# Zero products on TensorE between small matrix products, and activation tables called up at chosen places

## The edit

Six `warm` steps are put between the folds of image 0 and ahead of its first `up`. Each is a product of 128 x 128 zeros with 256 columns of zeros into PSUM bank 2, which holds nothing then. On ScalarE two activations over one column are added: a Sqrt (`ts`) behind the first drain of the convolutions, and a Gelu (`tg`) ahead of the first Gelu. The compiler loads a table ahead of the first activation that needs it. The zeros are the tile of the first Gelu's output, cleared at the start and not yet written.

```diff
 PE_ORDER
-    outer.0.0 project.1.2 fold.0.0 fold.0.1 fold.0.2 fold.0.3 up.0.0 up.0.1 outer.1.0 up.0.2 down.0.1 down.0.0
-    outer.1.1 outer.1.2 outer.1.3 fold.1.0 up.0.3 fold.1.1 fold.1.2 down.0.3 fold.1.3 down.0.2 up.1.0 up.1.1 down.1.0
+    outer.0.0 project.1.2 fold.0.0 warm.0.256 fold.0.1 warm.1.256 warm.2.256 fold.0.2 warm.3.256 fold.0.3 warm.4.256
+    warm.5.256 up.0.0 up.0.1 outer.1.0 up.0.2 down.0.1 down.0.0 outer.1.1 outer.1.2 outer.1.3 fold.1.0 up.0.3 fold.1.1
...
 ACT_ORDER
-    relu_t.0.0.4 relu_t.0.0.3 drain.0.0.1.0.2 drain.0.0.1.0.0 drain.0.0.1.1.0 drain.0.0.1.0.1 drain.0.0.1.1.1
+    relu_t.0.0.4 relu_t.0.0.3 drain.0.0.1.0.2 ts drain.0.0.1.0.0 drain.0.0.1.1.0 drain.0.0.1.0.1 drain.0.0.1.1.1
...
-    root.0.0 relu_x.1.3 squares.1.0 relu_x.1.2 squares.1.3 root.1.1 squares.1.2 root.1.0 root.1.3 root.1.2 gelu.0.0
+    root.0.0 relu_x.1.3 squares.1.0 relu_x.1.2 squares.1.3 root.1.1 squares.1.2 root.1.0 root.1.3 root.1.2 tg gelu.0.0
...
+        spare = sb("spare", [P, 2])
...
-                if kind == "w1_high":
+                if kind == "ts":
+                    act.wait_ge(constants, 4)
+                    nc.scalar.activation(spare[:, 0:1], ln_eps[:, :], ACT.Sqrt)
+                elif kind == "tg":
+                    nc.scalar.activation(spare[:, 1:2], ln_eps[:, :], ACT.Gelu)
+                elif kind == "w1_high":
...
-                if kind == "conv":
+                if kind == "warm":
+                    wait_free(pe, LAST_USER[SMALL_BANK[1]])
+                    mm(ps[:, SMALL_BANK[1], 0:step[2]], zeros[:, 0:P], zeros[:, 0:step[2]], start=True, stop=True)
+                elif kind == "conv":
```

More of the change, by code:

```diff
@@ L93 @@
     prod.1.2.1.1.1 project.0.0 project.1.1 prod.1.2.1.1.2 outer.0.3 project.1.0 project.1.3 outer.0.2 outer.0.1
-    outer.0.0 project.1.2 fold.0.0 fold.0.1 fold.0.2 fold.0.3 up.0.0 up.0.1 outer.1.0 up.0.2 down.0.1 down.0.0
-    outer.1.1 outer.1.2 outer.1.3 fold.1.0 up.0.3 fold.1.1 fold.1.2 down.0.3 fold.1.3 down.0.2 up.1.0 up.1.1 down.1.0
-    down.1.1 up.1.3 up.1.2 down.1.3 down.1.2
+    outer.0.0 project.1.2 fold.0.0 warm.0.256 fold.0.1 warm.1.256 warm.2.256 fold.0.2 warm.3.256 fold.0.3 warm.4.256
+    warm.5.256 up.0.0 up.0.1 outer.1.0 up.0.2 down.0.1 down.0.0 outer.1.1 outer.1.2 outer.1.3 fold.1.0 up.0.3 fold.1.1
+    fold.1.2 down.0.3 fold.1.3 down.0.2 up.1.0 up.1.1 down.1.0 down.1.1 up.1.3 up.1.2 down.1.3 down.1.2
 """)
```

## What the kernel has to compute

```python
for _ in range(3):
    t = relu(conv(x, w1) + b1)
    x = x + (conv(t, w2) + b2) / 3
x = relu(x)
qkv = einsum('oc,bchw->bhwo', qkv_w, x)        # 8 heads of 8 channels
k, v = ln(k, kln_w, kln_b), ln(v, vln_w, vln_b)
kv = einsum('bhnd,bhne->bhde', k, v) / N
o = einsum('bhnd,bhde->bhne', q, kv)
u = gelu(einsum('oc,bchw->bohw', o1_w, o + x))
out = gelu(einsum('oc,bchw->bohw', o2_w, u) + x)
```

## The kernel as it stood

| what | value |
|---|---|
| time, median of 3 runs | 200.53 us (199.8 to 200.91) |
| profiled execution: time, span of its slowest core | 201.01 us, 199.3 us (core 5) |
| spans and mean clock of cores 0 to 7 | 197.9, 198.4, 198.0, 198.1, 196.9, 199.3, 198.2, 198.6 us; clock 0.983 on cores 1, 5 and 7, 0.991 on the others |
| busy on core 5 | TensorE 189.4 us (95%), VectorE 172.6 us (87%), ScalarE 95.2 us (48%) |
| chain that ended last, by engine | TensorE 79%, ScalarE 7%, VectorE 6%, DMA 4% |
| core 5, 160 to 165 us | TensorE 4.88, VectorE 5.00, ScalarE 4.97 us busy of 5 |
| TensorE idle ahead of folds 1, 2, 3 and the first up of image 0 | 0.31, 0.80, 0.53, 0.99 us |
| activation table loads on ScalarE | 3 of 1.28 us: at the start, ahead of the first root (149.19 us), ahead of the first Gelu (174.79 us) |
| ScalarE idle ahead of the drain at 29.99 us | 1.20 us |

### Its profile

The page is one execution under the profiler, slowest core; times in us unless marked ns, Lnnn a source line. Parts: engine busy times, 40 slices in busy tenths (PEclk is TensorE's granted clock), DMA queues, the critical chain, the costliest instruction groups (busy, mean ns, idle before and its releaser), DMA issues.

```text
span 199.3 us, 3019 instructions; the slowest of 8 cores (196.9 to 199.3 us)
## 1 busy us (share of the span) xinstructions
PE 189.4 (95%) x1008; PEld 152.1 (76%) x1008; DVE 172.6 (87%) x360; ACT 95.2 (48%) x171; POOL 9.6 (5%) x78
## 2 busy tenths in 40 slices
PE   6999999999999999999999999999999898499993
PEld 3479988888889999888887889988888777345430
DVE  0399998999999999899999999799999899993540
ACT  2430323663452222266423263504299999953263
POOL 7000100000000000001000000200000000000000
PEclk9999999999999999999999999999999999959999
DMA  5980000000000000000000000000000000000243
GB/s 116 234 295 6 5 2 0 0 0 0 3 2 0 0 3 2 0 0 0 0 0 3 0 2 0 0 3 0 0 2 3 0 0 5 0 0 30 91 158 146
DMA packets 2607, 5.53 MB, mean 28 GB/s; under 512 B 288, under 2 KB 288, under 8 KB 2592
## 3 DMA queue, kind: packets, MB, share of 16 engines
q1 hardware_dynamic: 2448, 5.07, 8.0%
q10 hardware_dynamic: 144, 0.27, 0.7%
HBM read 3.25 MB, written 2.10 MB: 27 GB/s over the span
## 4 chain that ended last, share of the span: by engine, by line
PE 79%; ACT 7%; DVE 6%; DMA 4%; issue 2%; ACTq 0%; DVEq 0%
PE ps L964 42%; PE ps L939 24%; PE ps L1035 5%; PE ps L1041 4%; DMA xs<-in_x 4%; PE ps L927 2%; DVE std L821 2%; PE ps L1007 1%; ACT squares L604 1%; ACT x_stage L588 1%; ACT ps L574 1%; DVE ts L837 1%; ACT kv_more L598 1%; ACT L611 1%; DVE scale L834 1%
## 5 line engine op out<-in xcount | busy, mean ns | idle before, releaser
L964 PE MATMUL ps<-planes,w_planes 128*128 128x256 f32 (+1 forms) x432 | 97.6, 382 | 0.6 <-ACT ps L557 0.6
L964 PEld LDWEIGHTS ps<-planes,w_planes 128*128 128x128 f32 x432 | 80.2, 188 | 15.5 <-issue 1.8
L529 ACT ACTIVATE ts<-ps,first_w 128x429 f32<-128x429 f32 (+1 forms) x15 | 8.9, 614 | 27.7 <-PE ps L939 27.7
L939 PE MATMUL ps<-x_high,w_high 128*128 128x430 f32 (+1 forms) x84 | 19.7, 369 | 0.0
L540 ACT ACTIVATE m<-ps 128x528 f32<-128x528 f32 x18 | 11.0, 610 | 16.9 <-PE ps L964 16.9
L939 PE MATMUL ps<-x_high,w_low 128*128 128x430 f32 (+1 forms) x84 | 18.5, 355 | 0.0
L939 PE MATMUL ps<-x_low,w_high 128*128 128x430 f32 (+1 forms) x84 | 18.4, 354 | 0.0
L939 PEld LDWEIGHTS ps<-x_high,w_high 128*128 128x128 f32 x84 | 15.7, 188 | 1.3 <-issue 0.6
L939 PEld LDWEIGHTS ps<-x_high,w_low 128*128 128x128 f32 x84 | 15.7, 188 | 0.5
L939 PEld LDWEIGHTS ps<-x_low,w_high 128*128 128x128 f32 x84 | 15.7, 188 | 0.5
L721 DVE TENSOR_TENSOR stepped<-ts 128x1056 f32<-128x1056 f32 x12 | 15.0, 1249 | 0.0
(11 more groups left out here) (126 smaller groups left out, 263.7 us busy)
## 6 DMA issues: line engine op xcount, KB each, us to landing
out<-x_stage SPq DMA_DIRECT2D x8, 256.0 KB, 2.3
xs<-in_x SPq DMA_DIRECT2D x7, 264.0 KB, 8.2
rest_w<-in_rest_in SPq DMA_DIRECT2D x1, 672.0 KB, 8.9
first_w<-in_first_in SPq DMA_DIRECT2D x1, 385.0 KB, 6.6
xs<-in_x ACTq DMA_DIRECT2D x1, 264.0 KB, 7.0
```

What stands on the lines that cost most here:

```text
L529: nc.scalar.activation(ts[i][:, 1 + first:1 + end, :].rearrange("p r s -> p (r s)"), ps[:, CONV_BANK["conv", s, i, c], 0:(end - first) * P ...
L939: last = mm(ps[:, CONV_BANK[step], 0:count], w1_part[w][:, r, slot, :], x_part[x][i][:, at:at + count], start=n == 0, stop=n == len(terms) ...
L964: last = mm(to, w_planes[k][:, plane, P * slot:P * (slot + 1)], tile[:, :, at:at + width], start=slot == 0 and not adds, stop=slot == 1, s ...
```

## Measured

Faster: a run takes 1.2% less time than it did.

| | before | changed |
|---|---|---|
| time, median | 200.72 us (199.8 to 201.03, 4 runs) | 198.29 us (198.09 to 198.58, 4 runs) |
| ratio | | 0.9881, 95% interval 0.9853 to 0.9908 |
| profiled execution: time, span of its slowest core | 201.01 us, 199.3 us (core 5) | 198.17 us, 196.4 us (core 1) |

The account below looks back on a forecast made before the run. TensorE at the lower clock was taken to set the end of the stretch behind image 0's folds, with VectorE's last normalisation limiting the gain. Sum: 200.5 - 2.5 + 0.2 - 0.4 = 197.8 us, range 196.8 to 199.2 us.

Parts of the forecast that it names:

- The clock's worth: Behind the folds of image 0: TensorE's clock holds at full, ending image 1's last outer product 2.5 us earlier.
- What sets the end of this stage: Last outer product of image 1: waits for VectorE's last normalisation, ending 180.86 us, so not all of 3.3 us arrives.
- The third of these terms: The up after the next outer product, behind image 0's folds: gives back 0.9 us at full clock.
- The delay of the folds: Folds of image 0: zero products, 2.7 us against 2.6 us of idle gaps, may delay them by about 0.2 us.
- The mis-sized term: Zero products between the folds of image 0: each half of a 512-column product, 1.88/4, about 0.45 us.
- The Sqrt table: ScalarE's 1.28 us load moves from 149 us to idle at 28 us; VectorE's 0.76 us wait bounds it; gain 0.4 us.
- The one-column Gelu: Gelu load on ScalarE: stays where it is; its one-column activation costs 0.2 us, off the path.
- two small terms: Folds of image 0 delayed by 0.2 us; moved Sqrt load on ScalarE gains 0.4 us.
- The slower case: Folds of image 0: clock falls despite zero products, which take 5.4 us; time about 202.5 us; chance of slower 0.04.

## Looking back

### Why the prediction was right, and which of its terms were off

**Main cause.** The kernel went from 200.72 to 198.29 us mostly because TensorE's clock no longer falls behind the folds of image 0, the four small products that turn its key-value matrix into one weight. Before, TensorE idled 0.31 to 0.99 us at a time between these small products, and then its granted clock was 0.50 (1.2 GHz) until about 176 us on some cores and 180 us on others. With six zero products in the gaps the clock was 1.00 on every core from 168 to 182 us. From the first up of image 0 (the first large product with the folded weight) to the first fold of image 1 it now takes 7.63 us on every core, where it took 8.72 to 10.13 us. With the zero products alone, without the two one-column activations, the kernel took 199.25 us and the clock held; with the activations alone it took 200.05 us and the clock fell; the kernel before took 200.54 us beside them. The Trainium skill ("TensorE: Matmul & The Clock Gate", What's actually happening) says that the gate that follows how busy the engine is has two settings only, half and full rate; the windows of these stages agree, with 0.50 and 1.00 in all but those next to a change.

**The clock's worth: right for the slowest core.** The prediction took 2.5 us, for a core whose clock was low for long. On that core, core 5, the stage from the first up of image 0 to the first fold of image 1 went from 10.13 to 7.63 us (core 1 after), so 2.50 us. On five of eight cores it was only 1.1 to 1.3 us (8.72 to 8.93 before). The time is that of the slowest core. In all 15 executions of the kernel before that were run beside the other kernels, and in its profiled one, the slowest core was one with a mean clock of 0.983, so one with a long low stretch; the cores with a short one had 0.990 or 0.991.

**What sets the end of this stage: right number, wrong engine.** The prediction expected up to 3.3 us back from products at full clock, and let VectorE's last normalisation hold the last outer product of image 1 (the sum of its key-value products), until about 7.3 us behind the first up. It did end there (173.78 to 181.11 us, 7.33 us), but the chain of waits runs through TensorE alone, so this step of the prediction named the wrong limit, and that its number came out is luck. Of this chain in the changed kernel, core 1 (start, length, what):

```profile
173.95 1.74 PE ps L1044 x4
175.68 0.61 PE ps L1016 x16
176.30 0.02 issue
176.32 1.10 PE ps L1044 x2
177.42 0.09 issue
177.51 1.96 PE ps L1050 x4
179.46 1.65 PE ps L1016 x48
181.11 0.02 issue
```

The same pieces of the kernel before, core 5:

```profile
174.22 3.78 PE ps L1035 x4
178.01 1.05 PE ps L1007 x16
179.06 1.70 PE ps L1035 x2
180.76 1.72 PE ps L1041 x4
182.48 1.57 PE ps L1007 x48
```

The 48 products at 179.46 us run without a break, and the last normalisation had ended at 180.35 us, before the last 16 of them, which need it and take the last 0.55 us or so of that piece (a third of 1.65 us, an estimate). VectorE was about 0.2 us from being in the way. Piece by piece the two ups gave 1.88 us (3.78 to 1.90), the outer product 0.44 us, and the third up with the 0.11 us of waits around it 0.49 us: 2.81 us, where the prediction had added up 3.3 us (1.9, 0.5 and 0.9). The third of these terms was halved from the 1.77 us that this up showed at the lower clock, but at full clock it shows 1.10 us. The two downs and the 48 products, already at full clock before, took 0.32 us more (1.96 + 1.65 - 1.72 - 1.57). That leaves 2.5 us. Why these took a little more was not tested.

**The delay of the folds: right sign, half the size.** The prediction took 0.2 us, from the sum of the zero products (six of 0.45 us, 2.7 us; 1.88/4 is rather 0.47, so 2.8 us) against the sum of the gaps (2.6 us). Measured: 4.41 instead of 4.04 us from the first fold to the first up, so 0.37 us. TensorE has no idle time in this stage any more, so the delay is what the zero products take less the gaps that they fill. From the end of one fold to the start of the next product there are now 0.56, 0.99, 0.56 and 0.89 us on core 1, where core 5 had gaps of 0.31, 0.80, 0.53 and 0.99 us before: 3.00 us against 2.63. The mis-sized term is the price of a zero product among small ones: 0.56 us for one and 0.89 to 0.99 us for two, not 0.45 us each. The first gap, the narrowest, paid most, 0.25 us. With products of 128 columns in place of 256 the folds had no delay (4.04 us), but then the stage behind took 7.71 instead of 7.63 us, and the clock fell on none to three of the eight cores, by execution.

**The Sqrt table: half the size.** Moving the 1.28 us load of the Sqrt table out of a full stretch of ScalarE was to bring 0.4 us of VectorE's wait of 0.76 us for ScalarE. All of it came: from the first project (the product that makes keys and values) to the first fold it takes 24.76 instead of 25.51 us, to 0.01 us on every core of every kernel with the moved load, and 25.5 us in the kernel with the zero products alone. VectorE had little other idle time in this part: from 150 to 170 us it was busy 18.90 of 20 us before (core 5), with this wait in the rest, and 19.66 us after (core 1). That this is why the gain came in full was not tested by itself. Of the other 0.5 us of the load, 0.41 us became a new wait of ScalarE for VectorE, ahead of the copy at 150.27 us (core 1). At its new place the load shows no cost: the drain behind it came 0.22 us later into a pause of 1.2 us. The Trainium skill ("ScalarE: Activation LUTs", What ACT_TABLE_LOAD costs) gives 1283 ns for a load; all three loads here show 1.28 us, before and after. It adds a drain of about 1380 ns for every switch to another set; here, before the change, the Sqrt load ran from 149.19 to 150.47 us and the next activation began at 150.48 us, so the switch cost its 1.28 us and no more. The same page (Table sets: the hidden batching unit) says that cheap functions such as relu and copy lie in every set. By that, an early Sqrt set also serves the copies and ReLUs behind it; the trace agrees, with three loads before and three after.

**The one-column Gelu.** As the prediction had it, the Gelu load stood ahead of the first Gelu before and stands there still, and the added call costs 0.20 us (175.49 us, ahead of the Gelu at 175.60 us), off the chain of waits above. Its own effect on the time was not measured.

**The sum.** On the slowest cores: -0.75 + 0.37 - 2.50 = -2.88 us by stages; the profiled executions differ by 2.84 us (201.01 to 198.17), as the two cores had begun their first project at nearly the same time (144.67 and 144.60 us). On a core with the short low stretch, for instance 8.93 to 7.63 us, it is -0.75 + 0.37 - 1.30 = -1.68 us. The medians differ by 2.43 us, between the two. The prediction of 197.8 us was 0.5 us low. It started from 200.5 us, and the median of the kernel before came to 200.72. Its two small terms erred against each other: the delay cost 0.17 us more and the table brought 0.35 us more than taken. With 0.37 and 0.75 us for these two, the medians leave 2.05 us to the clock, not 2.5. The likely reason, argued and not tested, is that only some cores had the longer stage (three of eight in the profiled execution, 9.48, 9.68 and 10.13 us, and one to five in the others), and the latest of a few cores begins earlier on average than the latest of all eight, which sets the time now. The slower case, with the clock falling in spite of the zero products, came on no core with 256 columns: no mean clock in the four executions is under 0.997.

### What to carry to other kernels

Where short products wait for one another through another engine, look at the granted clock of the stage that follows, core by core; its price falls on the large products behind the gap, not in the gap. Filler products paid here although they were longer than the gaps: 0.37 us lost against 1.1 to 2.5 us won on each core. Price them from records beside small products and not as a part of a large product's time (one took 0.56 us here where 0.45 was reckoned), and read the clock of all cores in several executions, for a shorter filler (128 columns here) held it on most of them only. A table load in a full stretch of ScalarE can be called up early by a one-column activation in a pause, and is worth the wait that it causes on the engine that is behind, here 0.75 of 1.28 us.

### What was not expected of the hardware

- The busy share of the records does not tell whether the clock holds. With zeros of 64 columns core 3 shows 1.62 of 2 us busy in 170 to 172 us and then fell to 0.50; with zeros of 128 columns core 7 shows 1.54 of 2 us in 172 to 174 us and stayed at 1.00. These runs don't settle how much filler is enough on every core.
- Two float32 zero products of 64 columns take 0.66 us in the records, two of 128 columns 0.71 us and two of 256 columns 1.13 us, so going from 128 to 64 columns saves next to nothing of the time shown.
- Idle times of at most 0.99 us each, between short products, are enough for the clock to fall to 0.50 on all eight cores. The same gaps led to low stretches of different length on the cores of one execution: before, from the first up of image 0 to the first fold of image 1, 8.72 us on core 4 and 10.13 us on core 5.
